# Graph network kernel: gathers without pauses, and node products of two GNN passes in column form

## The chip, the cores and the metric

The kernel runs on one core of one Trainium2 chip. The metric is the device time of one execution in microseconds (us): the median of several runs, beside one execution taken by the profiler. Engines are named as in the profile: PE is TensorE's matmul (PEld its weight load), DVE is VectorE, ACT is ScalarE, POOL is GpSimd, SP is SyncE, which issues most DMAs.

## What is computed

A graph has 100,000 nodes with 128 channels and 50,000 edges, sorted by destination. Two networks follow each other, each behind a layer norm with ReLU and a residual:

```python
h = jnp.maximum(_layernorm(x), 0.0)
for m in range(3):                       # GAT, with self loops
    h = h + sigmoid(gat_conv(h, src, dst, Ws[m], att_src[m], att_dst[m], bias[m]))
x = x + h
z = jnp.maximum(_layernorm(x), 0.0)
for We, be, Wn, bn in layers:            # GNN, 3 layers
    e = relu(concat([z[src], z[dst]] + ([e] if it exists)) @ We + be)
    agg = segment_sum(e * edge_weight[:, None], dst)
    z = relu(concat([z, agg]) @ Wn + bn)
return x + z
```

A node that is no edge's destination needs none of the gathers; such nodes take a path that is dense from end to end.

## The kernel before

The 50,000 edges are padded to 98 groups (`GE`) of 512 edges, each group four tiles (`U` = 4) of 128. The program has nine stages, each ended by `end_phase`, which clears semaphores and holds all engines together.

- **Setup** loads constants, builds indices and masks on VectorE and stores them to DRAM. The marks of each group's last edges go out as `[98, 128, 4]` (lines 485 to 487). Bias rows for the GAT (`brow3`) and for the GNN (`brow7`, lines 415 to 419) are built at its end.
- **Node pass**: the dense path over all nodes.
- **Edges pass** (`edges_pass`): rows of the edges' destinations are loaded, normalised, dotted and stored. Beside it POOL gathers the source rows of the first 32 groups (`FIRST`) for the first GAT layer, four indirect DMAs a group, and after each group waits until these have landed (line 1052).
- **gat 0, 1, 2** (`gat_pass`): per group four gathers by POOL (line 1447), dots of the gathered rows on VectorE (line 1271), a softmax per segment of seven groups (`SG` = 7) whose columns are copied at line 1260, and then scaling, sums, product and the new rows. The loops are written as `flat`: in step s each engine does each of its functions for group s minus its lag. The ring of gathered rows holds 32 groups in gat 0 and 20 in the others; a gather waits for `scaled` of the group that had its buffer. Behind the four gathers of a group stands `pause`: POOL clears a [128, 512] tile and waits for that (lines 1065 to 1068). In gat 2 the marks are loaded once (line 1416).
- **net 0, 1, 2** (`net_pass`): per group four gathers of source rows (line 1738), and in net 0 and net 1 a `pause` (lines 1622 to 1625, 1743). All engines run `pipeline`, which orders each engine's functions by hand, with lags: in step s, function by function, the group is s minus (lag minus the smallest lag). TensorE's order in net 0 and net 1 is `[(4, enter), (5, weights), (7, nodes), (5, edges)]` (line 1828), so step s does `enter` of s, `weights` of s-1, `nodes` of s-3, `edges` of s-1. VectorE's is `[(4, propagate), (6, messages), (6, totals)]` (line 1912).

In a net pass `enter` (L1767, L1772) turns the destinations' own rows into bank 1 and the gathered rows into bank 0. `propagate` (L1882) is a scan on VectorE that carries a destination's row along its edges, from bank 1; ScalarE copies bank 0 (L1835). `edges` (L1779, L1782 only from net 1 on, L1784) makes the edge features, ScalarE's ReLU (L1842) takes them to SBUF. `weights` (L1788) spreads the edge weights over 128 partitions into bank 4 or 5, by turns. `messages` (L1889) multiplies the two, `totals` (L1895) sums along edges. `nodes` (L1795, L1799, L1801) makes new rows directly in row form: one bf16 product of seven rows for bias and mask, then for each tile two products with 128 columns whose weights are the tile's own columns; ScalarE's ReLU takes the rows out (L1847), and SP stores them. The mask adds -1e30 to the rows of edges that do not own their destination, so that these become zero.

```python
def weights(g):
    after(pe, msg, g, NR)     # waits until msg has counted g - NR + 1 groups; NR is 2 in net 0 and net 1
    T.matmul(norm_of(g), lhsT=ones3[:, :], rhs=n3[g][:, :], start=True, stop=True).then_inc(norm, 1)
```

Net 2 makes its node product in column form (L1815, L1816), with one bank for `weights` that stands behind `edges` in TensorE's order (line 1826), and scatters to the output, so that POOL issues eight indirect DMAs a group there. It has no `pause`.

Of the kernel before, what the change touches and what calls it, by code (L numbers as in the profile page):

```python
# [8 lines left out]
C = 128  # L9
P = 128  # L10
U = 4
# [21 lines left out]
SG = 7  # L33
# [13 lines left out]
PAUSE = 512  # L47
# [111 lines left out]
def build(nc, x, edges, edge_w, dst_rows, src_lookups, bnd_rows, bnd_cols, bnd_numbers, slot_numbers, node_numbers,  # L159
# [19 lines left out]
    last_marks = dram("last_marks", [GE, P, U])  # L179
# [11 lines left out]
    with ExitStack() as ctx:  # L191
# [45 lines left out]
        brow7 = [sb(f"brow7_{l}", [3 + U, U, C], bf16) for l in range(LAYERS)]  # L237
# [8 lines left out]
        with ExitStack() as c1:  # L246
# [47 lines left out]
            with nc.Block() as block:  # L294
                @block.vector
                def _(v):
# [162 lines left out]
                def _(sp):  # L459
# [457 lines left out]
        def edges_pass(first_rows, first_gathered):  # L917
# [5 lines left out]
            with ExitStack() as c2:  # L923
# [4 lines left out]
                with nc.Block() as block:  # L928
# [126 lines left out]
        def gat_pass(l, rows_before, gathered_before):  # L1055
# [7 lines left out]
            looked, paused, n_pause = sem(f"g{l}_lookups_kept"), sem(f"g{l}_paused"), [0]  # L1063

            def pause(q):
                n_pause[0] += 1
                Q.memset(idle[:, :], 0.0).then_inc(paused, 1)
                q.wait_ge(paused, n_pause[0])
# [15 lines left out]
            with ExitStack() as c2:  # L1084
# [33 lines left out]
                with nc.Block() as block:  # L1118
# [240 lines left out]
                    def _(sp):  # L1359
# [54 lines left out]
                        def load_marks(g):  # L1414
                            if g == 0:
                                with nc.allow_non_contiguous_dma("marks of each group's edges"):
                                    sp.dma_start(marked[:, :].rearrange("p (g u) -> p g u", u=U),
                                                 last_marks.rearrange("g p u -> p g u")).then_inc(rl, 16)
# [19 lines left out]
                    def _(q):  # L1438
                        def gather(g):
# [12 lines left out]
                            pause(q)  # L1452
# [160 lines left out]
        def net_pass(l):  # L1613
# [6 lines left out]
            rw, paused, n_pause = sem(f"n{l}_out_rows_loaded"), sem(f"n{l}_paused"), [0]  # L1620

            def pause(q):
                n_pause[0] += 1
                Q.memset(idle[:, :], 0.0).then_inc(paused, 1)
                q.wait_ge(paused, n_pause[0])
            fs, rs, sc = (sems(f"n{l}_{k}", UE) for k in ("feats_stored", "rows_stored", "scattered"))
            ones, src_t, src_c, own_t, own_c, edge, relu, norm, msg, total, node, rows = (sem(f"n{l}_{k}") for k in (
                "ones", "src_transposed", "src_copied", "own_transposed", "own_propagated", "edge", "edge_relu", "norm",
# [8 lines left out]
            def first_edge(g):  # L1637
                return g.at(P * U) if up else (GE - 1) * P * U - g.at(P * U)

# [12 lines left out]
            with ExitStack() as c2:  # L1652
# [5 lines left out]
                m7 = ring("m7", UE, (3 + U, P), bf16)  # L1658
# [8 lines left out]
                mid, yT, oT = (ring(k, 3, (P, P * U)) if last_layer else None for k in ("midT", "yT", "oT"))  # L1667
                per_load = 16 * (3 + (not last_layer))
                NR = 1 if last_layer else 2
# [7 lines left out]
                def norm_of(g):  # L1677
                    return flat_banks[4 + g.c % NR]

                with nc.Block() as block:  # L1680
                    @block.sync
                    def _(sp):
                        sp.wait_ge(ones, UE)
# [3 lines left out]
                        def load(g):  # L1687
# [11 lines left out]
                            if not last_layer:  # L1699
                                sp.dma_start(m7[g][3:3 + U, :], not_owner[:, ds(first_edge(g) + (1 if up else 0), P * U)]  # L1700
                                             .rearrange("a (u e) -> (a u) e", u=U)).then_inc(ld[b], 16)
# [4 lines left out]
                        def load_mid(g):  # L1706
                            after(sp, mid_t, g, UE)
                            settle(sp)
                            sp.dma_start(mk[g][:, :], last_marks[ds(group(g), 1), :, :].rearrange("a p u -> (a p) u"))\
# [13 lines left out]
                        pipeline(sp, GE, [(2, load)] + ([(4, load_mid)] if last_layer else [(6, store_feats), (8, store_rows)]), UE)  # L1723
# [6 lines left out]
                    def _(q):  # L1730
# [3 lines left out]
                        def gather(g):  # L1734
# [7 lines left out]
                            if not last_layer:  # L1742
                                pause(q)
# [17 lines left out]
                    def _(pe):  # L1761
# [24 lines left out]
                        def weights(g):  # L1786
                            after(pe, msg, g, NR)
                            T.matmul(norm_of(g), lhsT=ones3[:, :], rhs=n3[g][:, :], start=True, stop=True)\  # L1788
                             .then_inc(norm, 1)

                        def nodes(g):
                            to = bank_of(6, g)
                            pe.wait_ge(total, g.count())
                            after(pe, rows, g, 2)
                            T.matmul(to[:, :, :], lhsT=m7[g][:, :], rhs=brow7[l][:, :, :], start=True, stop=False,  # L1795
                                     skip_group_check=True)
                            for u in range(U):
# [29 lines left out]
                        else:  # L1827
                            pipeline(pe, GE, [(4, enter), (5, weights), (7, nodes), (5, edges)], UE)

                    @block.scalar  # L1830
                    def _(a):
# [12 lines left out]
                        def relu_rows(g):  # L1844
                            after_dma_of(a, rs, g, 3)
                            a.wait_ge(node, g.count())
                            S.activation(xn[g][:, :, :], bank_of(6, g)[:, :, :], ACT.Relu).then_inc(rows, 1)  # L1847
# [19 lines left out]
                        else:  # L1867
                            pipeline(a, GE, [(4, copy_src), (7, relu_rows), (5, relu_edges)], UE)

                    @block.vector  # L1870
                    def _(v):
                        for k in range(UE):
                            V.memset(m7.buffers[k][:, :], 1.0).then_inc(ones, 1)

# [42 lines left out]
        idle = sb("idle", [P, PAUSE])  # L1917
# [78 lines left out]
```

## Time and profile before

| what | us |
|---|---|
| median of 3 runs (6331.53 to 6348.2) | 6341.57 |
| profiled execution | 6320.08 |
| its span, first to last instruction | 6318.3 |
| setup, to the node pass's first DMA | 81.1 |
| node pass, to the edges pass's first gather | 1842 |
| edges pass | 263 |
| gat 0, gat 1, gat 2 | 499, 633, 693 |
| net 0, net 1, net 2 | 603, 607, 1096 |

Over the span PE is busy for 80%, DVE 70%, ACT 55%, POOL 61%; the mean granted TensorE clock is 0.918 of full speed. These shares are averages over stages with different limits, so the stage is what has to be read. The rows of a timeline give start, duration, engine, line, operation, tiles and shapes; "x4" stands for four instructions merged, and a bracket tells how long the engine was idle before and what released it. Busy time of PE is modelled, so the distance of two starts says more than a duration. A gather's row is the time in which POOL issues it; its data land later.

### The profile page before, as it was taken

The numbers are of one execution on the slowest core, as the hardware profiler recorded it, in microseconds if no ns is written. First come the engines' busy times: TensorE is split into PE (matmuls) and PEld (weight loads), VectorE is DVE, ScalarE is ACT, GpSimd is POOL, SyncE is SP. The second block draws the span as 40 slices with busy tenths as digits, with TensorE's granted clock in tenths as the row PEclk, the third lists the DMA queues.
The fourth block names the chain that finished last, engine by engine and source line by source line (L and its number), as shares of the span: only waits on it lengthen the run. The fifth ranks groups of instructions, "written<-read, shape, count | busy, mean of one in ns | idle before, by whom it ended". The sixth has DMA issues, their size and how long they took to land. (4 is left out here: it accounts for less than half of the span.)

```text
span 6318.3 us, 100882 instructions
## 1 busy us (share of the span) xinstructions
PE 5047.9 (80%) x23702; PEld 3012.6 (48%) x23702; DVE 4400.7 (70%) x12021; ACT 3470.4 (55%) x7591; POOL 3877.4 (61%) x3991
## 2 busy tenths in 40 slices
PE   3999999999975578837783777798889996777765
PEld 2566666666641144424441444465556663333332
DVE  5988898989856699858875999555545554444443
ACT  3888888888856667725661666433323333333332
POOL 2544444444403377377747775487868876777777
PEclk9999999999988888968886888899999999999997
DMA  9999987777647567636655877666567764443432
GB/s 171 304 305 299 303 294 240 242 242 244 214 152 226 175 205 221 189 123 186 188 172 139 261 256 246 195 188 188 188 200 231 231 215 135 124 126 122 124 119 81
DMA packets 934348, 1274.08 MB, mean 202 GB/s; under 512 B 273590, under 2 KB 423799, under 8 KB 927411
## 3 DMA queue, kind: packets, MB, share of 16 engines
q1 hardware_dynamic: 721002, 1063.92, 51.3%
q0 software_dynamic: 112896, 202.19, 12.8%
q10 hardware_dynamic: 100016, 3.20, 1.2%
q8 instruction: 148, 2.42, 0.2%
q14 instruction: 286, 2.34, 0.1%
HBM read 623.49 MB, written 654.07 MB: 202 GB/s over the span
## 5 line engine op out<-in xcount | busy, mean ns | idle before, releaser
L1738 POOL DMA_INDIRECT n_xs<-table,look x1176 | 1251.2, 1064 | 516.4 <-issue 294.3
L1882 DVE TENSOR_TENSOR_SCAN n_dT<-n_km,n_dT,bank 128x512 f32<-128x512 uint8 x291 | 372.4, 1280 | 1082.0 <-PE bank L1767 1082.0
L1447 POOL DMA_INDIRECT g_xs<-table,look x784 | 796.2, 1016 | 385.5 <-issue 178.9
L629 POOL DMA_INDIRECT p_rows<-in_x_dram,dst_ix x392 | 388.0, 990 | 516.3 <-DMA raw_rows<-p_rows 260.7
L637 POOL DMA_INDIRECT table<-slot_pair,map_ix x392 | 396.6, 1012 | 455.5 <-ACT n_sg L745 246.9
L1842 ACT ACTIVATE n_eT<-bank,edge_b 128x512 f32<-128x512 f32 x294 | 202.2, 688 | 820.5 <-PE bank L1784 820.5
L673 PE MATMUL bank<-n_xT,gat_w 128*128 128x512 f32 (+1 forms) x1176 | 542.8, 597 | 18.6 <-ACT n_xT L737 16.6
L692 PE MATMUL bank<-n_zT,wn 128*128 128x512 f32 (+1 forms) x1176 | 539.2, 594 | 6.6 <-ACT n_zT L737 6.6
L1752 POOL DMA_INDIRECT out_dram<-n_xn,n_row_of x392 | 398.5, 1017 | 143.1 <-issue 117.2
L1562 ACT ACTIVATE g_xw<-g_xs,g_cols 128x128 f32<-128x128 f32 x1176 | 370.9, 387 | 96.9 <-DVE g_cols L1260 55.8
L1271 DVE CUSTOM_DVE_ANT_0 g_junk<-g_xs,v_src 128x128 f32<-128x128 f32 x1176 | 271.4, 283 | 190.1 <-DMA g_xs<-table,look 189.4
L868 DVE COPY n_ro<-bank 128x512 f32<-128x512 f32 (+1 forms) x392 | 256.4, 685 | 197.9 <-PE bank L702 135.0
L1526 PE MATMUL bank<-gat_w,g_acc 128*128 128x128 f32 x2352 | 394.0, 318 | 0.0
L1895 DVE TENSOR_TENSOR_SCAN n_aT<-n_km,n_aT,n_mT 128x512 f32<-128x512 uint8 x291 | 374.1, 1285 | 22.6 <-DVE n_mT L1889 15.0
L841 DVE TENSOR_TENSOR n_xT<-n_xT,n_sg 128x512 f32<-128x512 f32 (+1 forms) x588 | 369.7, 683 | 8.8 <-ACT n_sg L745 4.3
L756 ACT ACTIVATE n_zT<-bank,node_b 128x512 f32<-128x512 f32 (+1 forms) x588 | 359.3, 673 | 24.3 <-PE bank L692 23.8
L1526 PEld LDWEIGHTS bank<-gat_w,g_acc 128*128 128x128 f32 x2352 | 331.5, 218 | 78.2 <-issue 78.2
L1290 DVE TENSOR_TENSOR_SCAN g_acc<-g_gb,g_acc,bank 128x512 f32<-128x512 f32 x291 | 367.2, 1262 | 2.1 <-PE bank L1516 1.7
L1835 ACT ACTIVATE n_sT<-bank 128x512 f32<-128x512 f32 x294 | 175.5, 597 | 336.8 <-PE bank L1772 323.2
L745 ACT ACTIVATE n_sg<-bank,gat_b 128x512 f32<-128x512 f32 (+1 forms) x588 | 358.0, 674 | 2.6 <-PE bank L673 2.6
L1447 POOL DMA_INDIRECT g_xs<-table,src_ix x264 | 273.6, 1036 | 121.8 <-issue 56.7
L702 PEld LDWEIGHTS bank<-ident,n_zT 128*128 128x128 f32 (+1 forms) x2352 | 269.4, 141 | 163.6 <-issue 159.0
(273 smaller groups left out, 12434.0 us busy)
## 6 DMA issues: line engine op xcount, KB each, us to landing
table<-n_ro SPq DMA_DIRECT2D x768, 256.0 KB
g_gb<-decays SPq DMA_DIRECT2D x294, 256.0 KB, 4.8
n_xd<-table SPq DMA_DIRECT2D x294, 256.0 KB
table<-g_xn SPq DMA_DIRECT2D x196, 256.0 KB
g_xo<-table SPq DMA_DIRECT2D x196, 256.0 KB
edge_feats<-n_eT SPq DMA_DIRECT2D x196, 256.0 KB
table<-n_xn SPq DMA_DIRECT2D x196, 256.0 KB, 3.1
n_ea<-edge_feats SPq DMA_DIRECT2D x196, 256.0 KB
```

The costliest lines, as they stand in the source:

```text
L629: q.indirect_dma_start(out=edge_rows[e % UX][:, u, :], out_offset=None, in_=x, in_offset=bass.IndirectOffsetOnAxis(ap=dst_ix[:, t:t + 1], ...
L637: q.indirect_dma_start(out=table0_pairs, out_offset=bass.IndirectOffsetOnAxis(ap=map_ix[:, t:t + 1], axis=0), in_=slot_pair[:, t, :], in_o ...
L673: T.matmul(banks[2 + m][:, :, 0:p], lhsT=gat_w[:, m, :], rhs=xT[m][g][:, :, 0:p], start=True, stop=True).then_inc(d_mm[m], 1)
L692: T.matmul(banks[2 + m][:, :, 0:p], lhsT=wn[m][:, 0, :], rhs=zT[m][g][:, :, 0:p], start=True, stop=True).then_inc(c_mm[m], 1)
L841: V.tensor_tensor(xT[m + 1][g][:, :, 0:p], xT[m][g][:, :, 0:p], sg[m][g][:, :, 0:p], ALU.add).then_inc(d_ad[m], 1)
L1447: q.indirect_dma_start(out=xs[g % XR][:, u, :], out_offset=None, in_=tables[l], in_offset=bass.IndirectOffsetOnAxis(ap=src_ix[:, t:t + 1] ...
L1526: last = T.matmul(to[:, u, :], lhsT=acc[g % 3][:, u * P:(u + 1) * P], rhs=gat_w[:, l, :], start=False, stop=True, skip_group_check=True)
L1562: last = S.activation(xw[g % 3][:, u, :], xs[g % XR][:, u, 0:C], ACT.Copy, scale=column(g, 0, u))
L1738: q.indirect_dma_start(out=xs.buffers[g % UE][:, u, :], out_offset=None, in_=tables[L], in_offset=bass.IndirectOffsetOnAxis(ap=look[:, t, ...
L1752: q.indirect_dma_start(out=out, out_offset=bass.IndirectOffsetOnAxis(ap=row_of[:, t:t + 1], axis=0), in_=xn.buffers[g % UE][:, u, :], in_o ...
L1882: V.tensor_tensor_scan(in_order(dT[g][:, :]), kept(g), in_order(flat_banks[1]), 0.0 if begins(g) else carry(dT[g.before(1)]), ALU.mult, AL ...
L1895: V.tensor_tensor_scan(in_order(aT[g][:, :]), kept(g), in_order(mT[g][:, :]), 0.0 if begins(g) else carry(aT[g.before(1)]), ALU.mult, ALU. ...
```

## The change

- `pause` goes from the GAT passes and the net passes, with its tile.
- In the edges pass POOL no longer waits for each group's gathers to land; gather t waits until `done` has counted t * 90 // 128 groups (whole division).
- In gat 1 and gat 2 the gather of group 10 (`SG + 3`) waits for the columns of the first segment.
- The marks are stored and loaded in the plain form `[128, 392]`, and net 2 loads four columns of it per group.
- In net 0 and net 1 `nodes` works in column form: two f32 products of 512 columns and one bf16 product of one row for the mask. ScalarE applies ReLU and bias (`gain_nodes`), TensorE turns the result back in four transposes into bank 5 (`turn_rows`), ScalarE copies the rows out (`copy_rows`). The seven-row tiles `m7`, their memsets and the `brow7` rows go. As bank 5 is taken, `weights` has bank 4 alone and waits for `msg` of the group before.

```diff
-    last_marks = dram("last_marks", [GE, P, U])
+    last_marks = dram("last_marks", [P, NT])
...
                     for l in range(LAYERS):
                         do(V.tensor_copy(brow3[l][:, :, :], brest[:, l:l + 1, :].broadcast_to([3, U, C])))
-                        for u in range(U):
-                            do(V.tensor_copy(brow7[l][:, u, :], ident[0:3 + U, 3 + u:4 + u].broadcast_to([3 + U, C])))
-                        seen()
-                        do(V.tensor_copy(brow7[l][0:3, :, :], brest[:, LAYERS + l:LAYERS + l + 1, :]
-                                         .broadcast_to([3, U, C])))
...
-                    with nc.allow_non_contiguous_dma("marks of each group's edges"):
-                        sp.dma_start(last_marks.rearrange("g p u -> p g u"),
-                                     last_mark[:, :].rearrange("p (g u) -> p g u", u=U)).then_inc(s_st, 16)
+                    sp.dma_start(last_marks, last_mark[:, :]).then_inc(s_st, 16)
...
                             for u in range(U):
                                 t = g * U + u
+                                ready(q, done, t * (GE - 8) // (FIRST * U))
                                 q.indirect_dma_start(
                                     out=first_rows[g][:, u, :], out_offset=None, in_=tables[0],
                                     in_offset=bass.IndirectOffsetOnAxis(ap=src_ix[:, t:t + 1], axis=0))\
                                  .then_inc(first_gathered[g], 16)
-                            q.wait_ge(first_gathered[g], 16 * U)
...
                             if l == 0:
                                 ready(q, looked, g - XR + 1)
+                            elif g == SG + 3:
+                                q.wait_ge(vb, marks["columns", 0])
...
-                            pause(q)
...
-                m7 = ring("m7", UE, (3 + U, P), bf16)
+                nm = ring("nm", UE, (1, P * U), bf16)
...
-                NR = 1 if last_layer else 2
...
-                    return flat_banks[4 + g.c % NR]
+                    return flat_banks[4]
...
-                        pipeline(sp, GE, [(2, load)] + ([(4, load_mid)] if last_layer else [(6, store_feats), (8, store_rows)]), UE)
+                        pipeline(sp, GE, [(2, load)] + ([(4, load_mid)] if last_layer else [(6, store_feats), (11, store_rows)]), UE)
...
                         def weights(g):
-                            after(pe, msg, g, NR)
+                            after(pe, msg, g)
...
                         def nodes(g):
-                            to = bank_of(6, g)
+                            to = flat_of(6, g)
                             pe.wait_ge(total, g.count())
-                            after(pe, rows, g, 2)
-                            T.matmul(to[:, :, :], lhsT=m7[g][:, :], rhs=brow7[l][:, :, :], start=True, stop=False,
-                                     skip_group_check=True)
-                            for u in range(U):
-                                e = slice(u * P, (u + 1) * P)
-                                T.matmul(to[:, u, :], lhsT=dT[g][:, e], rhs=wn[l][:, 0, :], start=False, stop=False,
-                                         skip_group_check=True)
-                                last = T.matmul(to[:, u, :], lhsT=aT[g][:, e], rhs=wn[l][:, 1, :], start=False, stop=True,
-                                                skip_group_check=True)
-                            last.then_inc(node, 1)
+                            after(pe, gained, g, 2)
+                            T.matmul(to, lhsT=wn[l][:, 0, :], rhs=dT[g][:, :], start=True, stop=False)
+                            T.matmul(to, lhsT=wn[l][:, 1, :], rhs=aT[g][:, :], start=False, stop=False)
+                            T.matmul(to, lhsT=ones3[0:1, :], rhs=nm[g][:, :], start=False, stop=True).then_inc(node, 1)
+
+                        def turn_rows(g):
+                            pe.wait_ge(gained, g.count())
+                            after(pe, rows, g)
+                            for u in range(U):
+                                last = T.transpose(banks[5][:, u, :], yT[g][:, u * P:(u + 1) * P], ident[:, :])
+                            last.then_inc(back, 1)
...
-                            pipeline(pe, GE, [(4, enter), (5, weights), (7, nodes), (5, edges)], UE)
+                            pipeline(pe, GE, [(4, enter), (5, weights), (7, nodes), (9, turn_rows), (5, edges)], UE)
...
-                            pipeline(a, GE, [(4, copy_src), (7, relu_rows), (5, relu_edges)], UE)
+                            pipeline(a, GE, [(4, copy_src), (8, gain_nodes), (10, copy_rows), (5, relu_edges)], UE)
```

## Rows read from the trace of the kernel before

**Rows 1.** Stretches: us, busy PE, PEld, DVE, ACT, POOL, PEclk, DMA share, GB/s
```profile
4011.70:4614.50 602.80, 530.24 (x2940) 353.66 (x2940) 309.44 (x301) 184.35 (x294) 465.98 (x490) 0.97 0.58 182
4614.50:5221.00 606.50, 590.22 (x3136) 383.37 (x3136) 308.85 (x297) 184.42 (x294) 465.41 (x490) 0.98 0.72 223
5221.00:6318.30 1097.30, 746.46 (x2646) 378.32 (x2646) 483.60 (x496) 344.21 (x784) 823.96 (x784) 0.91 0.39 119
3318.20:4011.70 693.50, 450.55 (x1781) 257.21 (x1781) 597.53 (x2344) 375.44 (x994) 458.42 (x490) 0.81 0.71 226
2685.30:3318.20 632.90, 424.96 (x1977) 238.95 (x1977) 468.00 (x1681) 332.77 (x798) 443.50 (x490) 0.80 0.55 167
```

**Rows 2.** Timeline: first gather of gat 1, gat 2, net 0, 1 and 2
```profile
2685.97 0.95 POOL L1447 DMA_INDIRECT g_xs<-table,look  x1 [80.22 <-POOLq L207]
...
3318.88 0.95 POOL L1447 DMA_INDIRECT g_xs<-table,look  x1 [73.43 <-POOLq L207]
...
4011.70 0.95 POOL L1738 DMA_INDIRECT n_xs<-table,look  x1 [118.46 <-POOLq L207]
...
4614.52 0.95 POOL L1738 DMA_INDIRECT n_xs<-table,look  x1 [20.52 <-POOLq L207]
...
5221.93 0.95 POOL L1738 DMA_INDIRECT n_xs<-table,look  x1 [25.65 <-POOLq L207]
```

**Rows 3.** Timeline of POOL in net 1: a group's last gather, the pause, the next
```profile
4902.43 0.94 POOL L1738 DMA_INDIRECT n_xs<-table,look  x1 [0.30 <-issue]
...
4903.37 0.54 POOL L1624 MEMSET idle<- 128x512 f32 x1
...
4904.18 0.95 POOL L1738 DMA_INDIRECT n_xs<-table,look  x1 [0.27 <-POOL idle L1624]
```

**Rows 4.** Timeline of one step of net 1 on PE and DVE
```profile
4902.28 0.60 PE L1767 MATMUL bank<-ident,n_xd 128*128 128x128 f32 x4
...
4902.92 1.28 DVE L1882 TENSOR_TENSOR_SCAN n_dT<-n_km,n_dT,bank 128x512 f32<-128x512 uint8 x1 [2.79 <-PE bank L1767]
...
4903.25 0.39 PE L1788 MATMUL bank<-n_n,ones 3*128 3x512 bf16 x1
...
4903.47 0.38 PE L1795 MATMUL bank<-brow,n_m 7*128 7x512 bf16 x1
...
4904.11 0.67 DVE L1889 TENSOR_TENSOR n_mT<-bank,n_eT 128x512 f32<-128x512 f32 x1
...
4905.67 1.02 PE L1779 MATMUL bank<-n_sT,we 128*128 128x512 f32 x2
...
4908.24 0.60 PE L1767 MATMUL bank<-ident,n_xd 128*128 128x128 f32 x4
```

**Rows 5.** Timeline of net 0: PE waits for a gather
```profile
4410.23 0.66 PE L1772 MATMUL bank<-ident,n_xs 128*128 128x128 f32 x4 [1.25 <-DMA n_xs<-table,look]
...
4410.82 0.09 PEld L1788 LDWEIGHTS bank<-n_n,ones 3*128 3x128 bf16 x1 [0.17 <-issue]
```

**Rows 6.** Timeline: the store of the marks, and the node pass's first load
```profile
48.60 0.43 SPq L486 DMA_DIRECT2D last_marks<-last_mark  x1
...
81.08 1.49 SPq L597 DMA_DIRECT2D n_xm<-in_x_dram  x3
```

**Rows 7.** A stretch at the end of setup, columns as in rows 1
```profile
74.00:76.00 2.00, 0.00 (x0) 0.00 (x0) 0.00 (x0) 0.00 (x0) 0.00 (x0) 1.00 0.39 1
```

**Rows 8.** Timeline: last copy, last gather of the edges pass; gat 0's first load
```profile
2161.35 0.68 DVE L1005 COPY en_dots<-bank 2x512 f32<-2x512 f32 x1 [0.34 <-DMA dots<-en_dots]
...
2173.74 0.94 POOL L1048 DMA_INDIRECT g_xs<-table,src_ix  x1 [0.30 <-issue]
...
2186.63 0.74 SPq L1363 DMA_DIRECT2D g_own_s<-dots  x2
```

**Rows 9.** Timeline of gat 1: group 9's last gather, the first segment's columns
```profile
2741.00 0.94 POOL L1447 DMA_INDIRECT g_xs<-table,look  x1 [0.30 <-issue]
...
2747.06 0.22 DVE L1260 COPY g_cols<-bank 128x56 f32<-128x56 f32 x1
```

More of the change, by code:

```diff
@@ L46 @@
 UE = 6
-PAUSE = 512
 UX = 3
@@ L236, in build @@
         brow3 = [sb(f"brow3_{l}", [3, U, C], bf16) for l in range(LAYERS)]
-        brow7 = [sb(f"brow7_{l}", [3 + U, U, C], bf16) for l in range(LAYERS)]
         s_cl = sem("constants_loaded")
@@ L1062, in gat_pass @@
             gx = gathered_before or sems(f"g{l}_gathered", XR)
[L1063 to L1068, printed above, removed]
+            looked = sem(f"g{l}_lookups_kept")
             ol, gl, rl_, xl = (sems(f"g{l}_{k}", n) for k, n in (("own_loaded", OR), ("decay_loaded", 4), ("rows_stored", 4),
@@ L1415, in load_marks @@
                             if g == 0:
-                                with nc.allow_non_contiguous_dma("marks of each group's edges"):
-                                    sp.dma_start(marked[:, :].rearrange("p (g u) -> p g u", u=U),
-                                                 last_marks.rearrange("g p u -> p g u")).then_inc(rl, 16)
+                                sp.dma_start(marked[:, :], last_marks).then_inc(rl, 16)
                         def store_normed(g):
@@ L1619, in net_pass @@
             ld, gx, ef, me = (sems(f"n{l}_{k}", UE) for k in ("loaded", "gathered", "feats_loaded", "mid_loaded"))
[L1620 to L1625, printed above, removed]
+            rw = sem(f"n{l}_out_rows_loaded")
             fs, rs, sc = (sems(f"n{l}_{k}", UE) for k in ("feats_stored", "rows_stored", "scattered"))
-            ones, src_t, src_c, own_t, own_c, edge, relu, norm, msg, total, node, rows = (sem(f"n{l}_{k}") for k in (
-                "ones", "src_transposed", "src_copied", "own_transposed", "own_propagated", "edge", "edge_relu", "norm",
+            src_t, src_c, own_t, own_c, edge, relu, norm, msg, total, node, rows = (sem(f"n{l}_{k}") for k in (
+                "src_transposed", "src_copied", "own_transposed", "own_propagated", "edge", "edge_relu", "norm",
                 "message", "total", "node", "rows"))
@@ L1638, in first_edge, with first_tile @@
                 return g.at(P * U) if up else (GE - 1) * P * U - g.at(P * U)
+            def first_tile(g):
+                return g.at(U) if up else (GE - 1) * U - g.at(U)
             def slots_of(t, g):
@@ L1666, in net_pass @@
                 xm = ring("xm", UE) if last_layer else None
-                mid, yT, oT = (ring(k, 3, (P, P * U)) if last_layer else None for k in ("midT", "yT", "oT"))
+                mid, oT = (ring(k, 3, (P, P * U)) if last_layer else None for k in ("midT", "oT"))
+                yT = ring("yT", 3, (P, P * U))
                 per_load = 16 * (3 + (not last_layer))
-                NR = 1 if last_layer else 2
                 def bank_of(k, g):
@@ L1699, in load @@
                             if not last_layer:
-                                sp.dma_start(m7[g][3:3 + U, :], not_owner[:, ds(first_edge(g) + (1 if up else 0), P * U)]
-                                             .rearrange("a (u e) -> (a u) e", u=U)).then_inc(ld[b], 16)
+                                sp.dma_start(nm[g][:, :], not_owner[:, ds(first_edge(g) + (1 if up else 0), P * U)])\
+                                  .then_inc(ld[b], 16)
                             if l:
@@ L1708, in load_mid @@
                             settle(sp)
-                            sp.dma_start(mk[g][:, :], last_marks[ds(group(g), 1), :, :].rearrange("a p u -> (a p) u"))\
+                            sp.dma_start(mk[g][:, :], last_marks[:, ds(first_tile(g), U)])\
                               .then_inc(me[g.slot], 16)
@@ L1741, in gather @@
                                  .then_inc(gx[g % UE], 16)
-                            if not last_layer:
-                                pause(q)
                         def scatter(g):
@@ L1842, in relu_edges, with gain_nodes, copy_rows @@
                             S.activation(eT[g][:, :], flat_of(2, g), ACT.Relu, bias=edge_b[:, l:l + 1]).then_inc(relu, 1)
-                        def relu_rows(g):
+                        def gain_nodes(g):
+                            a.wait_ge(node, g.count())
+                            after(a, back, g, 3)
+                            S.activation(yT[g][:, :], flat_of(6, g), ACT.Relu, bias=node_b[:, l:l + 1]).then_inc(gained, 1)
+                        def copy_rows(g):
                             after_dma_of(a, rs, g, 3)
-                            a.wait_ge(node, g.count())
-                            S.activation(xn[g][:, :, :], bank_of(6, g)[:, :, :], ACT.Relu).then_inc(rows, 1)
+                            a.wait_ge(back, g.count())
+                            S.activation(xn[g][:, :, :], banks[5][:, :, :], ACT.Copy).then_inc(rows, 1)
                         def mask_mid(g):
@@ L1867, in _ @@
                         else:
-                            pipeline(a, GE, [(4, copy_src), (7, relu_rows), (5, relu_edges)], UE)
+                            pipeline(a, GE, [(4, copy_src), (8, gain_nodes), (10, copy_rows), (5, relu_edges)], UE)
                     @block.vector
                     def _(v):
-                        for k in range(UE):
-                            V.memset(m7.buffers[k][:, :], 1.0).then_inc(ones, 1)
                         def begins(g):
@@ L1916, in build @@
         look = sb("look", [P, NT, MW], i32)
-        idle = sb("idle", [P, PAUSE])
         with ExitStack() as c3:
```

1 line of the change is left out of this document (removed).

## The prediction

> **What bounds the kernel now.** I read the busy time by stage first, then the places where one pass ends and the next begins, then single steps of each stage that the change touches. In the stage table [rows 1] no engine is full in the two GNN passes net 0 and net 1 except TensorE in net 1 (590 of 607 us); POOL has 466 of 603 and of 607 us, but it is the pace-setter: the first gather of each pass and the end of the last one [rows 2] give 4594.0 - 4011.7 = 582.3 us in net 0 and 5196.3 - 4614.5 = 581.8 us in net 1, 5.94 us for each of 98 groups in both, although net 1 has one product more per group. What a group costs POOL is in [rows 3]: the clearing memset starts at 4903.37, where the fourth gather ends, and the next gather starts 0.81 us later, at 4904.18; between two gathers of a group there are 0.30 us. So the pause costs 0.51 us a group. TensorE is close behind: one step of net 1 takes it 4908.24 - 4902.28 = 5.96 us without a gap [rows 4].
>
> In the middle GAT pass (gat 1) POOL sets the pace too: its gathers run for 3318.88 - 73.43 - 2685.97 = 559.5 us, 5.71 us a group [rows 2], and VectorE is busy for 468 of 633 us. In gat 2 VectorE has 598 of 694 us [rows 1], nearly all of the stage behind its start, so faster gathers find a full engine. gat 0 has 32 of 98 groups gathered ahead. Net 2 issues eight indirect DMAs a group and no pause; the change leaves its order alone.
>
> **The change part by part.** All sums are against the profiled execution, 6320.1 us (span 6318.3); it lies 21.5 us under the median of the runs, 6341.6, and I carry differences over to that median.
>
> *GNN passes, the main term.* The rows of the node product now go through bank 5, so the norm product has one bank in place of two, and TensorE's `weights(g)` waits for `msg` of group g-1 instead of g-2. TensorE's order in a step s is own transposes and source transposes of s, weights of s-1, nodes of s-3, (new) turn of s-5, edges of s-1. VectorE's order is propagate of s, then messages and totals of s-2. So weights of s-1 needs messages of s-2, and these stand on VectorE behind the scan of s, which needs the own transposes that TensorE has just done in this very step. The loop is closed inside a step: transposes (0.60 us), scan (1.28), multiplication (0.67). In [rows 4] the transposes start at 4902.28 and the multiplication ends at 4904.11 + 0.67 = 4904.78, 2.50 us later; today the norm product starts at 4903.25, 0.97 us after. The new wait is 2.50 - 0.97 = 1.53 us a step. Queued behind it on TensorE are nodes, turn and edges, and all that follows waits for these.
>
> The work itself: the old node part runs from L1795 (4903.47) to L1779 (4905.67), 2.20 us. The new one has two f32 products of 512 columns at (4908.24 - 4905.67) / 3 = 0.857 us each, one bf16 product of one row at 0.22 us (L1788 to L1795; nearest row, three rows deep) and four transposes at half of the 0.97 us that eight take: 1.71 + 0.22 + 0.49 = 2.42 us, 0.22 us more. A step of net 1 becomes 5.96 + 1.53 + 0.22 = 7.71 us, of net 0, without one product of 0.857, 6.85 us; both are above POOL without its pause (5.94 - 0.51 = 5.43), so POOL gives nothing back here. The first three steps have no message to wait for: 95 x (7.71 - 5.94) = +168 and 95 x (6.85 - 5.94) = +86 us. The pipeline is two steps deeper; their short steps at the end cost about 3 us a pass. Together +260 us. Bounds per step: 0.15 us either way for hand-over times that I read off one step, 28 us over both passes.
>
> Covered: ScalarE gets one more copy of 0.6 us a group, but has 184 of 603 us busy [rows 1]; its copy of s-6 is done some 3 us into the step, before the turn (at about 4.7) asks for its bank. SP's store of rows is three steps later, and the copy that reuses the buffer comes three steps after its predecessor's store is due, some 20 us. The mask's load is one row of 1 KB instead of four of 256 bytes.
>
> That TensorE does not step over such a wait is in [rows 5]: in net 0 the source transposes stand 1.25 us for a gather, and L1788, which needs nothing of it, comes only behind them. The Trainium skill (page "TensorE: Matmul & The Clock Gate", section "Step-by-step: what each phase is for") lets weight loads be pulled ahead while matmuls keep program order. By that the 0.09 us load of L1788 could slip into the wait, an estimate of 196 x 0.09 = 18 us less; the row shows the load behind the transposes as well.
>
> *Clock.* TensorE now idles about a fifth of each step. Net 0 with its waits has a granted clock of 0.97, net 1 without 0.98, net 2, with some 5 us idle per group, 0.91 [rows 1]. Nearest is net 0; I take 0.02 to 0.03 less clock: 5% of the time at the lower of the two levels (1.2 against 2.4 GHz) loses half of TensorE's part (0.8) there, 2%, of some 1,470 us hardly 30; I take +20, with 0 and +90 (0.91) as ends.
>
> *Setup.* The marks are stored as 12,544 pieces of 16 bytes. The store is issued at 48.60 and the node pass starts at 81.08 [rows 6]; the DMA engines are still at it between 74 and 76 us, at 1 GB/s [rows 7], and the step to the next phase takes the last 5 us. As a plain [128, 392] store it should land some 3 us after its issue, near 52, so the phase ends 24 us earlier. VectorE loses 15 small casts there, which I cost at nothing: the landing of that store covers them, before and after; without that cover they would be a gain. -24, ends -20 and -26.
>
> *Edges pass.* Its own work ends with the copy at 2161.35, whose store needs 2 to 3 us more, while POOL, waiting for each group of gathers to land, issues its last at 2173.74; the next pass starts at 2186.63 [rows 8]. Released by `done` (the last gather after 89 of 98 groups), the gathers end before the pass does: about -12. They are squeezed into less time beside loads and stores that keep the DMA engines near full, which I price at +1, ends -14 and +6; -11.
>
> *GAT passes without the pause.* gat 1: 98 x 0.51 = -50, but the new wait for the first segment's columns holds gather 10 from the end of gather 9 (2741.00 + 0.94) to the copy of the columns (2747.06 + 0.22) [rows 9]: +5.3. VectorE would be at 90%, so I take -40, ends -20 and -48. gat 2: a start that is 9 pauses shorter (4.6 us), no 16-byte marks at its start; -9, ends 0 and -20. gat 0: VectorE-bound, 0.
>
> Sum: +260 + 20 - 24 - 11 - 40 - 9 = **+196 us**, 6516 against the profiled execution, 6538 against the median.
>
> **The rivals.**
> - *The wait does not bite* (faster). If messages of s-2 were ready when TensorE reaches weights of s-1, net 0 would follow POOL, -0.51 x 98 = -50, net 1 TensorE's own work, 6.18 against 5.94, +24. With +6 for the depth and -84 for the rest: -104, 6238. The point that decides is whether L1889 ends before 0.97 us of the step. For it: nothing but a misreading of the order; against it the 2.50 us of [rows 4].
> - *The clock falls as in net 2.* With 0.91 [rows 1] in both passes +90 in place of +20: 6608, and more if steps of 7.7 us drift to gat 1's 0.80. For it: the gap now comes in every step. Against: net 0 had gaps of 1.25 us and kept 0.97.
> - *Pauses and releases change nothing* (that part of the change does not do what it says). If gathers back to back only land later, gat 1, gat 2 and the edges pass keep their times: +60, 6598. Against it: in gat 1 POOL never waits for a buffer, and VectorE has 165 us idle.
>
> **How the numbers follow.** Forecast 0.70, wait does not bite 0.08, clock 0.12, pauses 0.10. The forecast's own range is 6485 to 6595; with the two slower rivals and their overlap 6480 to 6630. The faster rival is left out. About 0.3% (19 us) is what a measurement of this kernel can tell from no change: faster 0.08, same 0.01, slower 0.91.
>
> **What would show it.** Right: in net 0 and net 1 TensorE idles some 1.5 us in each step ahead of the norm product, released by the multiplication on VectorE; steps of 6.9 and 7.7 us; POOL waiting for source transposes, as it hardly does now; the node pass starting near 57 us; the last edges gather ahead of the last dots copy; gathers of gat 1 at about 5.2 us. Wrong: the norm product following the transposes at once, net passes at or under 600 us, or a granted clock well under 0.95 there.

## The result, and the profile after

The kernel after takes 6610.3 us (median of 8 runs) against 6338.8 before: 1.043 times as long, 95% interval 1.0419 to 1.0442. Its profiled execution has 6604.5 us and a span of 6602.7, 284.4 more than the profiled span of before.

The stage table after, from gat 1 to net 2 (columns as in rows 1):

```profile
2639.40:3233.10 593.70, 407.10 (x1977) 227.81 (x1977) 467.70 (x1681) 332.94 (x798) 396.25 (x392) 0.82 0.59 178
3233.10:3919.70 686.60, 452.24 (x1781) 259.22 (x1781) 595.45 (x2339) 375.22 (x994) 402.00 (x392) 0.81 0.71 228
3919.70:4664.90 745.20, 579.87 (x2156) 284.68 (x2156) 308.55 (x294) 230.72 (x392) 378.74 (x392) 0.98 0.46 147
4664.90:5509.40 844.50, 676.48 (x2352) 325.67 (x2352) 308.48 (x294) 230.69 (x392) 377.63 (x392) 0.96 0.51 160
5509.40:6602.70 1093.30, 745.19 (x2646) 377.66 (x2646) 482.67 (x490) 344.20 (x784) 818.57 (x784) 0.92 0.39 119
```

The third and fourth rows are the loss. Net 0 goes from 602.8 us [rows 1] to 745, net 1 from 607 to 844, while no engine in net 0 is busy for more than 580 us: something waits. gat 1 is 39 us shorter, gat 2 is 7.

One step of net 1 after, as in rows 4 (the timeline, PE, PEld and DVE; the next step begins with the last row):

```profile
4899.94 0.60 PE L1747 MATMUL bank<-ident,n_xd 128*128 128x128 f32 x4
...
4900.58 1.28 DVE L1865 TENSOR_TENSOR_SCAN n_dT<-n_km,n_dT,bank 128x512 f32<-128x512 uint8 x1 [4.84 <-PE bank L1747]
...
4901.78 0.67 DVE L1872 TENSOR_TENSOR n_mT<-bank,n_eT 128x512 f32<-128x512 f32 x1
...
4902.50 0.09 PEld L1768 LDWEIGHTS bank<-n_n,ones 3*128 3x128 bf16 x1 [1.76 <-DVE n_mT L1872]
4902.50 0.39 PE L1768 MATMUL bank<-n_n,ones 3*128 3x512 bf16 x1 [1.52 <-DVE n_mT L1872]
...
4902.82 1.13 PE L1775 MATMUL bank<-n_dT,wn 128*128 128x512 f32 x2
...
4903.78 1.02 PE L1776 MATMUL bank<-n_aT,wn 128*128 128x512 f32 x2
...
4904.73 0.09 PEld L1777 LDWEIGHTS bank<-n_nm,ones 1*128 1x128 bf16 x1 [0.76 <-issue]
4904.73 0.39 PE L1777 MATMUL bank<-n_nm,ones 1*128 1x512 bf16 x1
...
4905.05 0.66 PE L1783 MATMUL bank<-ident,n_yT 128*128 128x128 f32 x4
...
4905.54 1.02 PE L1759 MATMUL bank<-n_sT,we 128*128 128x512 f32 x2
...
4908.12 0.60 PE L1747 MATMUL bank<-ident,n_xd 128*128 128x128 f32 x4
```

The chain reads from the top: own transposes, scan, multiplication, and only then the norm product, 2.56 us into the step, where rows 4 had it after 0.97. The row names the wait, 1.52 us for the multiplication on VectorE. The step is 4908.12 - 4899.94 = 8.18 us in place of 5.96; net 0's is 7.32 in the same way. (A product of f32 with 512 columns is one instruction of the kernel and two records, "x2".)

The page's groups of instructions after (busy and mean ns of one, then idle time and its releaser):

```profile
L1720 POOL DMA_INDIRECT n_xs<-table,look x1176 | 1177.4, 1001 | 1096.0 <-PE bank L1752 508.2
...
L1768 PE MATMUL bank<-n_n,ones 3*128 3x512 bf16 x294 | 113.7, 387 | 299.6 <-DVE n_mT L1872 299.6
```

All of the norm product's idle time, 299.6 us, has this one releaser: 1.53 us for each of 196 groups. POOL, which set the pace of net 0, now waits for the source transposes.

The ends of two smaller stages, from the timeline: the plain store of the marks with the node pass's first load (rows 6 before), and the edges pass's last gather and last copy with gat 0's first load (rows 8 before).

```profile
48.46 0.43 SPq L478 DMA_DIRECT2D last_marks<-last_mark  x1
...
53.04 1.51 SPq L588 DMA_DIRECT2D n_xm<-in_x_dram  x3
...
2112.32 0.94 POOL L1040 DMA_INDIRECT g_xs<-table,src_ix  x1 [0.87 <-ACT en_h L1008]
...
2133.91 0.68 DVE L996 COPY en_dots<-bank 2x512 f32<-2x512 f32 x1 [0.45 <-DMA dots<-en_dots]
...
2137.07 0.74 SPq L1349 DMA_DIRECT2D g_own_s<-dots  x2
```

Setup ends 28 us earlier (81.08 to 53.04). The edges pass took 263.2 us and takes 241.0; its gathers now end 21 us ahead of its own work.

### The profile page after: what moved, and what is told of

It is laid out like the page before. It is cut to its first block and busy times, and to the rows that moved or that the text cites. A ratio compares the mean times of both kernels' runs of the same rounds, so it can differ in the third digit from the quotient of the medians.

```text
span 6602.7 us, 97572 instructions
## 1 busy us (share of the span) xinstructions
PE 5164.7 (78%) x22134; PEld 2876.7 (44%) x22134; DVE 4393.7 (67%) x11988; ACT 3563.7 (54%) x7787; POOL 3546.7 (54%) x3533
## 5 line engine op out<-in xcount | busy, mean ns | idle before, releaser
L1720 POOL DMA_INDIRECT n_xs<-table,look x1176 | 1177.4, 1001 | 1096.0 <-PE bank L1752 508.2
L664 PE MATMUL bank<-n_xT,gat_w 128*128 128x512 f32 (+1 forms) x1176 | 541.5, 596 | 18.5 <-ACT n_xT L728 16.5
L1768 PE MATMUL bank<-n_n,ones 3*128 3x512 bf16 x294 | 113.7, 387 | 299.6 <-DVE n_mT L1872 299.6
L693 PE MATMUL bank<-ident,n_zT 128*128 128x128 f32 (+1 forms) x2352 | 310.2, 277 | 40.1 <-issue 13.0
```

Of the source, the lines that this page charges most:

```text
L664: T.matmul(banks[2 + m][:, :, 0:p], lhsT=gat_w[:, m, :], rhs=xT[m][g][:, :, 0:p], start=True, stop=True).then_inc(d_mm[m], 1)
L693: last = T.transpose(banks[5 + m][0:p, k, :], zT[m + 1][g][:, k, 0:p], ident[:, :])
L1720: q.indirect_dma_start(out=xs.buffers[g % UE][:, u, :], out_offset=None, in_=tables[L], in_offset=bass.IndirectOffsetOnAxis(ap=look[:, t, ...
```

## The experiments

Theory W: the one norm bank closes a loop inside a step (transposes, scan, multiplication, norm product), and TensorE stands for it in order. Rival F: what was lost is the new node form itself, or the fall of the clock with it. Stages are compared by the first gather of one pass to the first gather of the next. A stage that no edit aims at still differs from run to run: net 2, whose order is the same in all, takes 1093 to 1102 us in the ten traces.

**weights_last** takes the kernel after and puts the norm product last in TensorE's step, when the multiplication is long done.

```diff
-pipeline(pe, GE, [(4, enter), (5, weights), (7, nodes), (9, turn_rows), (5, edges)], UE)
+pipeline(pe, GE, [(4, enter), (7, nodes), (9, turn_rows), (5, edges), (5, weights)], UE)
```

> The changed kernel, with the norm product (weights of s-1) moved behind edges in TensorE's order of net 0 and net 1, where net 2 has it. Theory W (the norm product waits for messages that stand behind this step's scan): the 1.5 us wait ahead of the norm product goes, steps fall from 7.32 to 5.8 us in net 0 and from 8.17 to 6.6 us in net 1, about 595 and 695 us for the passes, 6315 us in all. Theory F (the column form itself is slow, the wait only fills time TensorE would lose elsewhere): another wait takes its place, passes stay near 745 and 845 us, 6560 to 6610 us.

Measured: 6270.0 us, 0.9901 of before (0.9881 to 0.9922), 340 us under the kernel after by an order alone, and 45 under W's own number. Net 0 took 581.6 us, net 1 663.8; the norm product waits for nothing:

```profile
4799.60 0.38 PE L1768 MATMUL bank<-n_n,ones 3*128 3x512 bf16 x1
4799.92 0.66 PE L1747 MATMUL bank<-ident,n_xd 128*128 128x128 f32 x4
...
4806.14 0.39 PE L1768 MATMUL bank<-n_n,ones 3*128 3x512 bf16 x1
4806.46 0.65 PE L1747 MATMUL bank<-ident,n_xd 128*128 128x128 f32 x4
```

The step is 6.54 us with TensorE busy throughout. W holds. But 6.54 is 0.58 over the 5.96 of rows 4, where I had priced the node part at 0.22 more: the first hint of a wrong term.

**messages_first** keeps TensorE's order and shortens the loop on VectorE, where the multiplication now stands ahead of the scan.

```diff
-pipeline(v, GE, [(4, propagate), (6, messages), (6, totals)]
-         + ([(8, propagate_mid), (9, add_mid)] if last_layer else []), UE)
+pipeline(v, GE, [(4, propagate), (6, messages), (6, totals), (8, propagate_mid), (9, add_mid)]
+         if last_layer else [(6, messages), (6, totals), (4, propagate)], UE)
```

> The changed kernel, with VectorE's order in net 0 and net 1 turned to messages, totals, propagate; TensorE's order is kept. Theory W: messages then start when the ReLU of the last step's edges is done, some 0.95 us into the step, and end at 1.7 instead of 2.56 us; the wait of the norm product shrinks from 1.5 to 0.7 us but stays, steps of 6.5 and 7.4 us, 6450 us. Theory F: 6590 to 6620 us, no change.

Measured: 6425.3 us, ratio 1.0144 (1.0117 to 1.0171). A step of net 0:

```profile
4301.71 0.69 DVE L1872 TENSOR_TENSOR n_mT<-bank,n_eT 128x512 f32<-128x512 f32 x1 [3.12 <-ACT n_eT L1823]
...
4302.46 0.38 PE L1768 MATMUL bank<-n_n,ones 3*128 3x512 bf16 x1 [0.68 <-DVE n_mT L1872]
```

Net 0's step is 6.48 us and its wait 0.68: the loop lost the scan, and what is left of it is the message's other input, which comes from ScalarE. W again; the wait follows the length of the loop.

**rows_rest** is the other side: the old row form with two norm banks, and all other parts of the change (no pauses, released gathers, plain marks). The cut shows it against the kernel after.

```diff
-    return flat_banks[4]
+    return flat_banks[4 + g.c % NR]
...
+T.matmul(to[:, :, :], lhsT=m7[g][:, :], rhs=brow7[l][:, :, :], start=True, stop=False,
+         skip_group_check=True)
```

> Every other part of the change (no pauses, released gathers, first-segment wait, plain marks) with the old node products in row form and two norm banks. If the parts add up: setup 28, edges pass 22, gat 1 39, gat 2 7 us shorter as in the changed kernel, net 0 at POOL's 5.43 us a group (about 550 us, 50 less), net 1 at TensorE's 5.96 us (about 600): 6190 us. Rival (gathers back to back in the net passes land no earlier, so net 0 stays near 600): 6240 us.

Measured: 6155.0 us, ratio 0.9718 (0.9698 to 0.9738), faster than both kernels and 35 us under what was expected. Net 0 and net 1:

```profile
3916.64:4442.44 525.80, 508.94 (x2940) 348.05 (x2940) 309.35 (x301) 184.35 (x294) 380.94 (x393) 0.98 0.67 209
4442.44:5049.15 606.71, 589.74 (x3136) 383.18 (x3136) 309.47 (x302) 184.41 (x294) 438.66 (x393) 0.98 0.73 223
```

Net 0 gains 77 us without the pauses, and net 1 nothing: TensorE, not POOL, was the bound of net 1 before. In net 0 TensorE now runs steps of 5.11 us without a gap, so POOL without its pause needs less than the 5.43 us I gave it. Against weights_last (581.6 and 663.8 us) the two passes are 56 and 57 us shorter: that is what the column form costs without the wait, about a quarter of what the kernel after loses to rows_rest in them. That far rival F was right.

**columns_alone** is the kernel before with the column form alone; pauses, landing waits and the marks in small pieces stay. The cut shows it against the kernel before.

```diff
-NR = 1 if last_layer else 2
...
+T.matmul(to, lhsT=wn[l][:, 0, :], rhs=dT[g][:, :], start=True, stop=False)
+T.matmul(to, lhsT=wn[l][:, 1, :], rhs=aT[g][:, :], start=False, stop=False)
+T.matmul(to, lhsT=ones3[0:1, :], rhs=nm[g][:, :], start=False, stop=True).then_inc(node, 1)
```

> The kernel before with the column form alone: pauses, landing waits in the edges pass and strided marks are kept. Theory W: POOL with its pause needs 5.94 us a group, under the steps of 7.3 and 8.2 us, so the pause costs nothing there and the passes take 745 and 845 us as in the changed kernel; 6338 + 380 = 6715 us. Rival (the unpaused gathers are what slows the net passes, by crowding the loads): net passes shorter than in the changed kernel, under 6600 us.

Measured: 6722.4 us (one run). Net 0 and net 1:

```profile
4029.08:4774.39 745.31, 579.99 (x2156) 284.63 (x2156) 308.48 (x294) 230.69 (x392) 475.17 (x491) 0.98 0.49 147
4774.39:5619.36 844.97, 676.21 (x2352) 325.09 (x2352) 308.52 (x294) 230.66 (x392) 474.98 (x490) 0.96 0.52 160
```

These are the kernel after's 745 and 844 to within 1 us. The pauses cost nothing there; POOL has time in each step.

**one_bank** splits the column form once more: the kernel before, row form and all, with one bank for the norm product.

```diff
-NR = 1 if last_layer else 2
+NR = 1
```

> The kernel before with the row form of the node products, the pauses and all else kept; only the norm product of net 0 and net 1 has one bank in place of two. Theory W (the wait is the norm product's, for the multiplication of the step before, and comes from the single bank alone): the norm product starts some 2.5 us after the own transposes in place of 0.97, released by the multiplication; TensorE's step in net 1 is 5.96 + 1.53 = 7.5 us and in net 0, without the product of 0.86 us, 6.6 us, which is over POOL's 5.94; net 1 grows by about 95 x 1.53 = 145 us, net 0 by 95 x 0.7 = 65 us, the kernel comes to 6320 + 210 = 6530 to 6550. What columns_alone has on top (net 0 745, net 1 845) would then be the node part: some 75 and 90 us. Rival N (the wait needs the turn of the rows as well, or the column form itself is what costs): net 0 and net 1 stay within 20 us of 603 and 607, the kernel at 6340 to 6370.

Measured: 6652.5 us, ratio 1.048 (1.0449 to 1.051), slower than the whole change and 100 us over what W expected. (Some 21 us of it lie ahead of gat 1, in stages that the edit leaves alone.) Net 0 took 687 us, net 1 833. Most steps are as W has them, 6.70 us in net 0 and 7.56 in net 1, that is 5.96 + 1.60. But in net 1 some 40 steps take 9.2 to 9.4 us. One of them, with the end of the step before:

```profile
4991.76 1.02 PE L1782 MATMUL bank<-n_ea,we 128*128 128x512 f32 x2
...
4996.21 0.39 PE L1788 MATMUL bank<-n_n,ones 3*128 3x512 bf16 x1 [1.70 <-DVE n_mT L1889]
...
4997.51 0.39 PE L1801 MATMUL bank<-wn,n_aT 128*128 128x128 f32 x2
...
4998.71 0.64 PE L1801 MATMUL bank<-wn,n_aT 128*128 128x128 f32 x2
4999.14 1.91 PE L1779 MATMUL bank<-n_sT,we 128*128 128x512 f32 x2
5000.84 1.34 PE L1782 MATMUL bank<-n_ea,we 128*128 128x512 f32 x2
...
5002.02 1.02 PE L1784 MATMUL bank<-n_dT,we 128*128 128x512 f32 x2
```

Products whose rows take 1.02 us at 2.4 GHz take 1.91 here, the price at 1.2 GHz; some two microseconds after the gap the clock is down (granted 0.50 from 4998.2 to 5001.4), and about 3 us later it is back. This recurs every second or third step, at 16.5 to 25 us, for the whole of net 1, and the granted clock of the stage is 0.90, in net 0 0.97. So the other half of rival F, the clock, is real in this kernel, though it cost the kernel after little.

**gap_filled_8** and **gap_filled_4** ask whether the gap is what lowers the clock. They are one_bank with transposes of the identity into an unused bank, put into the gap; nobody reads them.

```diff
+if not last_layer:
+    for u in range(8):
+        T.transpose(banks[5][:, u % U, :], ident[:, :], ident[:, :])
 after(pe, msg, g, NR)
```

> one_bank (net 1 833 us at a granted clock of 0.90, steps of 7.56 us at full clock and about 9.2 where the clock dropped) with eight transposes of the identity into an unused bank ahead of the norm product's wait in net 0 and net 1, about 0.97 of the 1.52 us that TensorE stands there; they feed nothing. Theory C (the half-clock steps of net 1 come from TensorE standing in that gap): the step stays at 7.56 us, since the transposes end before the multiplication does, the clock of net 1 goes to 0.97 or 0.98 and the pass to 765 us (about 75 less); net 0, at 0.97 already, stays within 5 us of 687. Rival L (the clock falls for the load of the stage, whatever the gap): net 1 stays at 833 us or grows, the clock at 0.90 or below.

> The same with four transposes, about 0.49 of the 1.52 us. Theory C: fewer half-clock steps than one_bank's, the clock of net 1 between 0.90 and 0.98, the pass between 765 and 833 us, as some dose of the gap is left; net 0 within 5 us of 687. Rival L: 833 us or more, 0.90 or below.

Net 1 of one_bank, of gap_filled_8 and of gap_filled_4 (each from its own stage table):

```profile
4725.87:5559.31 833.44, 666.10 (x3136) 436.60 (x3136) 309.29 (x302) 184.37 (x294) 474.79 (x490) 0.90 0.53 163
```

```profile
4704.86:5468.55 763.69, 681.02 (x3920) 474.62 (x3920) 309.33 (x301) 184.37 (x294) 475.34 (x491) 0.99 0.58 177
```

```profile
4706.54:5471.60 765.06, 639.99 (x3528) 432.14 (x3528) 309.29 (x301) 184.55 (x294) 476.70 (x490) 0.98 0.58 177
```

More work on TensorE, 70 us less time: theory C of the expectations holds, and four transposes do what eight do, which I had not expected. Behind the first two, which fill the pipeline, no step of gap_filled_8's net 1 is longer than 7.74 us. The kernels as a whole took 6570.3 and 6563.8 us. Net 0 came to 678 and 677 us, 9 to 10 less than one_bank's, twice what I allowed: its few long steps went too. The Trainium skill (page "TensorE: Matmul & The Clock Gate", section "What's actually happening") has the lower clock as the default that activity lifts; these two runs agree.

**stage_edits** is the kernel after with one edit in each of four stages: later gathers in the edges pass, no wait for the columns in the GAT passes, no mask product in net 0, and the mask product first in net 1.

```diff
-ready(q, done, t * (GE - 8) // (FIRST * U))
+ready(q, done, t * GE // (FIRST * U))
...
-elif g == SG + 3:
-    q.wait_ge(vb, marks["columns", 0])
...
+if l:
+    T.matmul(to, lhsT=ones3[0:1, :], rhs=nm[g][:, :], start=True, stop=False)
+T.matmul(to, lhsT=wn[l][:, 0, :], rhs=dT[g][:, :], start=not l, stop=False)
+T.matmul(to, lhsT=wn[l][:, 1, :], rhs=aT[g][:, :], start=False, stop=True).then_inc(node, 1)
-T.matmul(to, lhsT=ones3[0:1, :], rhs=nm[g][:, :], start=False, stop=True).then_inc(node, 1)
```

> The kernel after, with one edit in each of four stages, read stage by stage and not by the total; net 0 leaves the mask out of its node products, so its output is not the reference's. (a) Edges pass: the 128 gathers for gat 0 are released to the very end (t x 98 / 128 in place of t x 90 / 128). If a phase end behind fresh gathers waits some 10 us for them as in the kernel before, and 2.5 us where they are older, gat 0 starts 6 to 9 us later than 2137 us with the last gather near 2133; if the 10 us of the kernel before had another cause, it starts within 2 us of 2137. (b) Net 0 without the mask product: if the node part is 3.04 us and not 2.64 because of a product of bf16 beside f32 products (a change of type, not the row itself), a step falls by 0.4 us or more, 7.32 to 6.9, and net 0 by some 40 us; if the product costs only its row, as I priced it, by 0.22 us, some 21 us. (c) Net 1 with the mask product ahead of the f32 products, directly behind the norm product, also bf16: with the change of type as the cost, one change fewer, a step falls by 0.2 us or more; if not, it stays at 8.18 us within 0.05. (d) gat 1 and gat 2 without the wait for the first segment's columns: if that wait costs its 5.5 us, gat 1 takes 588 us; if the gathers had that time in hand, 594 us as before the edit.

Measured, stage by stage (one run, 6618.5 us as a whole):

(b) Without the mask product net 0 took 695.8 us, 49 less; most steps are 6.85 us in place of 7.32. The mask product is worth 0.47 us a step, not 0.22. (c) Net 1's full-clock steps are 7.92 us in place of 8.18. The rows there, mask product (L1774) first:

```profile
4904.77 0.38 PE L1766 MATMUL bank<-n_n,ones 3*128 3x512 bf16 x1 [1.70 <-DVE n_mT L1871]
...
4904.84 0.09 PEld L1774 LDWEIGHTS bank<-n_nm,ones 1*128 1x128 bf16 x1
...
4904.99 0.38 PE L1774 MATMUL bank<-n_nm,ones 1*128 1x512 bf16 x1
...
4905.30 1.13 PE L1775 MATMUL bank<-n_dT,wn 128*128 128x512 f32 x2
...
4906.26 1.02 PE L1776 MATMUL bank<-n_aT,wn 128*128 128x512 f32 x2
```

Behind another bf16 product it costs 4904.99 - 4904.77 = 0.22 us. In the kernel after, between f32 products, the product ahead of it takes 4904.73 - 4903.78 = 0.95 in place of 0.86, it takes 0.32 itself, and the transposes behind it 0.49 in place of 0.44. The change of type costs, not the row. The weight loads go with it: behind the other bf16 product the mask's load starts 0.15 us ahead of its product (4904.84), between f32 products, in the kernel after, only with it (4904.73). In net 0 and net 1 of both traces every load at a change of type starts within 0.02 us of its product, and loads between f32 products mostly start 0.11 or 0.43 us ahead. That the load is the whole cost of the change was not tried by itself. As a whole net 1 got longer, 906 us at a clock of 0.87, since 61 of its 98 steps took 9.2 to 9.8 us, by half-clock stretches like those of one_bank.

(d) gat 1 took 592.5 us against 593.7. The wait for the columns, 5.46 us at POOL in the kernel after, did not come back whole, and the gathers got a little longer (mean 1011 to 1019 ns). How much it is worth this one run can't tell: the four kernels that have this gat 1 with the wait take 593.7 to 599.6 us. gat 2 lost the same wait and took 681.6 us, against 685.1 to 687.6 in those four.

(a) gat 0 starts at 2140.07, 3.0 us later, of which 1.0 lies ahead of the edges pass:

```profile
2128.88 0.95 POOL L1040 DMA_INDIRECT g_xs<-table,src_ix  x1 [1.07 <-ACT en_h L1008]
...
2134.32 0.68 DVE L996 COPY en_dots<-bank 2x512 f32<-2x512 f32 x1 [0.46 <-DMA dots<-en_dots]
2140.07 0.74 SPq L1349 DMA_DIRECT2D g_own_s<-dots  x2
```

Neither number that I had given: the last gather came 5 us ahead of the last copy, not with it. Counted from the end of the last gather the next phase starts 10.2 us later here and 12.0 us in rows 8; counted from the end of the last copy, 5.1 us here and 2.5 in the kernel after and the three others whose gathers are long done. That fits a phase end that waits some 10 us for fresh POOL gathers, but it is argued from these distances. What fills those microseconds no trace shows: in the kernel before no engine is busy and no data moves in the last ten (columns as in rows 1).

```profile
2176.00:2186.00 10.00, 0.00 (x0) 0.00 (x0) 0.00 (x0) 0.00 (x0) 0.00 (x0) 0.50 0.00 0
```

## Why the prediction was right, term by term

The forecast's case happened: slower, by the wait, where it was said to stand. The measured median, 6610.3 us, is 72 us above the number. It lies within the whole range, 6480 to 6630, but 15 us above the end of the forecast's own, 6485 to 6595. The room above 6595 was there for the two slower rivals, and neither came; that the range held is luck in that part. The sum was +196 us; the spans differ by 284:

| term | predicted, us | measured, us |
|---|---|---|
| net 0 and net 1, clock included | +280 | +142, +237 |
| net 2 | 0 | -4 |
| setup | -24 | -28 |
| edges pass | -11 | -22 |
| gat 0, gat 1, gat 2 | 0, -40, -9 | +4, -39, -7 |

- **The wait** was read right: 1.53 us a step predicted from rows 4, 1.60 by one_bank's step less that of rows 4, 299.6 us in all on the page. It stands where I put it, and three experiments move it as the loop says.
- **The node part** is the term that was mis-sized, far beyond the 0.15 us a step that the bounds allowed. "0.22 us more" measured 0.62 (8.18 - 7.56 in net 1, 7.32 - 6.70 in net 0). I took the one-row product at the 0.22 us of a product that follows another of its type, and each f32 product at the pace it has among f32 products. The 0.40 us missed lie around the three changes of type behind the wait, about 0.1 on each of four products: L1768 takes 0.32 in place of 0.22, L1775 and L1776 0.96 and 0.95 in place of 0.86, L1777 0.32 in place of 0.22. 0.40 x 95 x 2 = 76 us of the 99 that net 0 and net 1 came out above the sum; the wait gives 13 of the rest and the clock 9.
- **POOL** gives nothing back in net 0 and net 1, as said; columns_alone shows that its pause was free there. But that POOL "sets the pace" was half wrong: in net 1 TensorE already did (rows_rest), and in net 0 the pause was worth 77 us, not 50.
- **The clock** came to about the predicted sum, not evenly: the stage's mean rose from 0.97 to 0.98 in net 0 and fell from 0.98 to 0.96 in net 1. Twelve steps of net 1 take 9.93 to 10.05 us in place of 8.18, and four of net 0 9.10 to 9.19 in place of 7.32, with products at half pace; together some 29 us (an estimate from these steps) against +20. One reading behind the term was wrong: by rows 1 TensorE idles (1097.3 - 746.5) / 98 = 3.6 us per group in net 2, not some 5. The rival "clock falls as in net 2" did not occur in the kernel after, but one_bank and stage_edits show that its 0.12 was no idle fear: with the same gap net 1 went to 0.90 and 0.87.
- **Weight loads**: by the Trainium skill (page "TensorE: Matmul & The Clock Gate", section "Step-by-step: what each phase is for") L1768's load might have slipped into the wait. It starts with its product, at 4902.50, as the trace of before had suggested; the loads between f32 products do run ahead.
- **Setup** and the **edges pass** gained more. The plain store let the phase end 4 us sooner than I thought. In the edges pass I reckoned with the gathers' own lateness and not with the time between the last gather and the next phase, 12 us in rows 8; with early gathers the phase ends 2.5 us behind its last copy.
- **The GAT passes**: gat 1 and gat 2 are right to 2 us, gat 0 is 4 us longer where nothing was forecast, which the scatter of a stage covers. In gat 1 one term was left out: without pauses a gather got longer (mean 997 to 1011 ns), 392 x 0.014 = 5.5 us. What the columns wait is worth beside it, 5.3 us in the sum, stays open.
- "Pauses and releases change nothing" falls with gat 1 and rows_rest; "the wait does not bite" with the norm product's row, 1.52 us.

## What to carry to other kernels

Before a buffer is taken from a ring, follow who frees the one that is left, and where that work stands in the same step: here one bank fewer put a chain through two engines between two neighbours on an in-order engine, and moving one instruction to the end of the step was worth 340 us. The other parts of the change were worth 2.8% by themselves (rows_rest); the wait and the column form hid that. Price a small product with its neighbours, not alone. And a stall that repeats in every step can have a second price, the clock's, which can change with a small edit that seems unrelated: look at the granted clock of the stage, not of the kernel.

## What the runs showed that I had not expected

- A gap of 1.52 to 1.70 us in every step lowered the clock in some stages and hardly in others: 0.97 and 0.98 at steps of 6.70, 6.85 and 7.32 us, 0.96 at 8.18, 0.90 at 7.56 and 0.87 at 7.92. (Some 20 us of half clock in each mean lie where one pass ends and the next begins.) The half-clock stretches come at regular distances. What makes one step length fall and another not was not tried.
- Half a microsecond of idle transposes in each gap gave back 68 us of 833.
- A bf16 product between f32 products costs 0.47 us, where behind another bf16 product it costs 0.22; at each change of type the weight load starts with its product and not ahead of it.
- A phase that ends just behind POOL gathers starts its successor 10 to 12 us after the last of them, although no engine is busy and no data moves for most of that time.
